# A graph network kernel: one-hot matrices from destinations read into all partitions, the first edge layer in halves, loads by pairs of chunks, a new order of the work

### What does this kernel compute?

```python
# first graph layer: rows of feat_out, taken at each edge's destination, weighted, summed by source
a_out = jax.ops.segment_sum(feat_out[dst] * ow[:, None], src, num_segments=N)

# second graph layer: an MLP over the 16 attributes of each edge
r = jax.nn.silu(edge_rbf @ M1)
r = jax.nn.silu(r @ M2)
r = jax.nn.silu(r @ M3)
tpw = (r @ M4).reshape(-1, 4, C)
```

### Which lines change?

The destinations are written once, as float32, into a new row `dst_row`. For each pair of chunks SyncE loads 256 of them into all 128 partitions (`dst_wide`), and one DMA, not two, brings the records of the pair; both offsets of a quad are read into registers together. VectorE compares `dst_wide` with a base that has the partition's number added and writes `whichT` directly, so the four transposes and ScalarE's copy of each quad are gone. The first MLP layer's four matmuls of 128 rows become four of 64 rows, on two halves of the partitions, into the two PSUM banks that have come free. ScalarE's row copy waits for VectorE's whole preparation of the quad. On TensorE and VectorE the order within a quad is new. The diff, cut to its core:

```diff
+                link(nc.vector.tensor_scalar(K.base[:, here], K.base[:, here], K.lane[:, :], None, ALU.add))
...
+        self.first = K.psum[:, 0:2, 0:2 * P].rearrange("p b (j t) -> p b j t", t=P)
...
         pe.wait_ge(self.attrT_ready, g + 1)
-        for j in range(4):
-            ins = self.nc.tensor.matmul(self.low[:, j * P:j * P + EP], self.m1[:, j, :], self.attrT, start=True, stop=True)
+        for j in range(2):
+            for half in range(2):
+                rows = slice(half * C, half * C + C)
+                ins = self.nc.tensor.matmul(self.first[:, half, j, 0:EP], self.m1[rows, 2 * half + j, :],
+                                            self.attrT[rows, :], start=True, stop=True)
         ins.then_inc(self.layer[0], 1)
...
-        self.nc.scalar.activation(self.hid[0].rearrange("p (j t) -> p j t", t=EP),
-                                  self.low.rearrange("p (j t) -> p j t", t=P)[:, :, 0:EP],
+        self.nc.scalar.activation(self.hid[0].rearrange("p (b j t) -> p b j t", b=2, t=EP), self.first[:, :, :, 0:EP],
                                   ACT.Silu).then_inc(self.acted[0], 1)
...
-        which = take(2, QUAD, P)
+        dst_wide = take(WIDE, 2, PAIR)
         whichT = take(2, QUAD * P)
...
             def turn(i):
                 for h in range(QUADS):
+                    n = i * QUADS + h
                     if not (isinstance(i, int) and i == 0 and h < RECS):
-                        sp.wait_ge(spread_out, (i * QUADS + h - RECS + 1) * QUAD)
-                    for c in range(QUAD):
-                        off = sp.value_load(K.tab[K.row["off"]:K.row["off"] + 1, bass.ds(i * SLOTS + QUAD * h + c, 1)],
-                                            min_val=0, max_val=EDGES)
-                        sp.dma_start(rec[:, h % RECS, c, :], records[bass.ds(off, P), :]).then_inc(rec_loaded[h % RECS], 16)
+                        sp.wait_ge(spread_out, (n - RECS + 1) * QUAD)
+                        hold(sp)
+                    if not (isinstance(i, int) and i == 0 and h < WIDE):
+                        sp.wait_ge(matched, n - WIDE + 1)
+                    hold(sp)
+                    for p, off in enumerate(offsets(nc, sp, K, i * SLOTS + QUAD * h)):
+                        sp.dma_start(dst_wide[:, h % WIDE, p, :], lanes_bc(dst_row[bass.ds(off, PAIR)])).then_inc(
+                            wide_loaded[h % WIDE], 16)
+                        sp.dma_start(rec[:, h % RECS, 2 * p:2 * p + 2, :],
+                                     records[bass.ds(off, PAIR), :].rearrange("(c p) w -> p c w", p=P)).then_inc(
+                                         rec_loaded[h % RECS], 16)
...
+            nc.vector.tensor_copy(W.spare, dst_i).then_inc(dst_ready, 1)
...
+                dve.wait_ge(wide_loaded[h % WIDE], LOAD * (QUADS // WIDE) * i + LOAD * (h // WIDE + 1))
+                if not (isinstance(i, int) and i == 0 and h < 2):
+                    dve.wait_ge(spread, n * 2 - 2)
+                TT(whichT[:, h % 2, :].rearrange("p (c e) -> p c e", e=P), dst_wide[:, h % WIDE, :, :].rearrange(
+                    "p a (m e) -> p (a m) e", e=P), bc(K.base[:, here].unsqueeze(2), [P, QUAD, P]), ALU.is_equal).then_inc(matched, 1)
                 dve.wait_ge(rec_loaded[r], LOAD * (QUADS // RECS) * i + LOAD * (h // RECS + 1))
                 if not (isinstance(i, int) and i == 0 and h < RECS):
                     dve.wait_ge(sent[h % RING], SENT * (QUADS // RING) * i + SENT * (h // RING - 1))
-                TT(local_all[:, here], rec[:, r, :, R_DST], K.base[:, here], ALU.subtract).then_inc(localised, 1)
+                nc.vector.scalar_tensor_tensor(local_all[:, here], rec[:, r, :, R_DST], K.lane[:, :], K.base[:, here],
+                                               ALU.add, ALU.subtract).then_inc(localised, 1)
                 nc.vector.tensor_copy(src_all.bitcast(I32)[:, here], rec[:, r, :, R_SRC].bitcast(I32))
                 nc.vector.tensor_copy(iw_all[:, here], rec[:, r, :, R_IW])
                 TT(shift[:, r, :], rec[:, r, :, R_PLACE], K.dump[:, (h * QUAD) % DUMPS:(h * QUAD) % DUMPS + QUAD],
                    ALU.subtract).then_inc(stepped, 1)
                 dve.wait_ge(localised, n + 1)
-                TT(which[:, h % 2, :, :], bc(K.count[:, 0:P].unsqueeze(1), [P, QUAD, P]),
-                   bc(local_all[:, here].unsqueeze(2), [P, QUAD, P]), ALU.is_equal).then_inc(matched, 1)
...
-                    j, q = ahead(i, h, 2)
-                    if not isinstance(j, int) or j < LAPS_X:
-                        if not (isinstance(j, int) and j == 0 and q < 2):
-                            dve.wait_ge(turned, j * QUADS + q - 1)
-                        prepare(j, q)
                     k = h // 2
                     if more(i, k, 0):
                         for p in (0, 1) if h % 2 == 0 else (2, 3):
                             mlp.dve_evacuate(dve, i, k, p)
                         if h % 2 and more(i, k, 4):
                             mlp.dve_attr(dve, i, k + 4)
+                    j, q = ahead(i, h, 2)
+                    if not isinstance(j, int) or j < LAPS_X:
+                        prepare(j, q)
...
+            act.wait_ge(dst_ready, 1)
+            act.dma_start(dst_row[0:EDGES].rearrange("(p c) -> p c", p=EP), W.spare).then_inc(dst_written, 16)
+            act.dma_start(dst_row[EDGES:EDGES + PAIR].rearrange("(p c) -> p c", p=1), far_row[:, :]).then_inc(dst_written, 16)
...
-            def turn_out(i, h):
-                act.wait_ge(turned, i * QUADS + h + 1)
-                nc.scalar.activation(whichT[:, h % 2, :], K.ps[h % 2][:, :], ACT.Copy).then_inc(turned_out, 1)
-
             def spread_of(i, h, p):
                 n = i * QUADS + h
                 if p == 0:
+                    act.wait_ge(prepared, n + 1)
...
-                    if not last:
-                        turn_out(*after)
...
-            def turn_which(i, h):
-                n = i * QUADS + h
-                pe.wait_ge(matched, n + 1)
-                if not (isinstance(i, int) and i == 0 and h < 2):
-                    pe.wait_ge(turned_out, n - 1)
-                for c in range(QUAD):
-                    ins = nc.tensor.transpose(K.ps[h % 2][:, c * P:(c + 1) * P], which[:, h % 2, c, :], K.ident[:, :])
-                ins.then_inc(turned, 1)
-
             def spread_pair(i, h, p, where):
                 n = i * QUADS + h
                 if p == 0:
-                    pe.wait_ge(turned_out, n + 1)
+                    pe.wait_ge(matched, n + 1)
...
                     where = buckets(nc, pe, K, "dst", i * SLOTS + QUAD * h)
                     spread_pair(i, h, 0, where)
-                    if more(i, k, 1):
-                        mlp.pe_layer23(pe, g + 1, h % 2)
-                    spread_pair(i, h, 1, where)
                     if h % 2 == 0:
+                        if more(i, k, 1):
+                            mlp.pe_layer23(pe, g + 1, 0)
                         if more(i, k, 0):
                             mlp.pe_weigh(pe, g, k, 0)
-                        turn_which(*after)
+                        spread_pair(i, h, 1, where)
                         if more(i, k, 2):
                             mlp.pe_layer1(pe, g + 2)
                         if more(i, k, 0):
...
                     else:
                         if more(i, k, 0):
                             mlp.pe_weigh(pe, g, k, 2)
-                        if not last:
-                            turn_which(*after)
+                        if more(i, k, 1):
+                            mlp.pe_layer23(pe, g + 1, 1)
+                        spread_pair(i, h, 1, where)
                         if more(i, k, 3):
...
+def offsets(nc, eng, K, at):
+
+    row = K.row["off"]
+    return nc.values_load_multi_w_load_instructions(
+        K.tab[row:row + 1, bass.ds(at, 2, 2)], engines=[eng.engine], min_val=0, max_val=EDGES,
+        skip_runtime_bounds_check_because="the offsets are clipped to the number of edges where they are made")[1]
+
+
+def lanes_bc(vec):
+
+    return vec.rearrange("(a d) -> a d", a=1).broadcast_to([P, vec.shape[0]])
...
-    records = nc.dram_tensor("records", [EDGES + P, REC], F32).ap()
+    records = nc.dram_tensor("records", [EDGES + PAIR, REC], F32).ap()
+    dst_row = nc.dram_tensor("dst_row", [EDGES + PAIR], F32).ap()
```

More of the change, by code:

```diff
@@ L236, in count_on_tensor @@
         PART = CHUNKS // 4
-        per = 3 if self.side == "dst" else 1
+        per = 4 if self.side == "dst" else 1
         for n in range(4):
@@ L442, in pe_attr @@
         pe.wait_ge(self.attr_ready, g + 1)
-        if not (isinstance(g, int) and g == 0):
-            pe.wait_ge(self.acted[0], g)
         self.nc.tensor.transpose(self.low[:, 0:EP], self.attr[:, k % 2, :],
@@ L601, in _ @@
                            allow_small_or_imprecise_dtypes=True)
+            nc.gpsimd.iota(K.lane[:, :], pattern=[[0, 1]], base=0, channel_multiplier=1,
+                           allow_small_or_imprecise_dtypes=True)
```

(46 more changed lines are left out.)

### What does the profiler show before the change?

The page is one execution under the profiler, slowest core; times in us unless marked ns, Lnnn a source line. Parts: engine busy times, 40 slices in busy tenths (PEclk is TensorE's granted clock), DMA queues, the critical chain, the costliest instruction groups (busy, mean ns, idle before and its releaser), DMA issues. The chain is left out here.

```text
span 11299.5 us, 158413 instructions
## 1 busy us (share of the span) xinstructions
PE 7639.6 (68%) x30911; PEld 5409.6 (48%) x30912; DVE 6103.5 (54%) x15358; ACT 3058.6 (27%) x9118; POOL 5184.2 (46%) x5011
## 2 busy tenths in 40 slices
PE   0255777777777757777777668996766667764284
PEld 0122444444444445556565336663555555553153
DVE  3795333333333346666666233335888888875413
ACT  0002444444444410000000122222555555541021
POOL 0002555555555567777777000003777777770000
PEclk9567898988889989999999888998999999997597
DMA  9612555555555556666666521005666666673212
GB/s 206 65 36 94 152 151 150 151 152 151 149 151 153 152 177 203 205 204 204 206 203 198 139 84 42 29 23 172 186 185 186 185 182 185 186 171 102 90 46 81
DMA packets 1380667, 1635.12 MB, mean 145 GB/s; under 512 B 560590, under 2 KB 1169664, under 8 KB 1353208
## 3 DMA queue, kind: packets, MB, share of 16 engines
q1 hardware_dynamic: 897725, 707.20, 22.4%
q0 software_dynamic: 241296, 667.87, 20.2%
q10 hardware_dynamic: 241448, 258.19, 7.2%
HBM read 1063.81 MB, written 604.08 MB: 148 GB/s over the span
## 5 line engine op out<-in xcount | busy, mean ns | idle before, releaser
L1699 POOL DMA_INDIRECT msg_got<-up,msg_index x1664 | 1879.4, 1129 | 2033.0 <-DVE msg_index L1711 1535.4
L837 POOL DMA_INDIRECT sent_rows<-exp_second_half x1664 | 1636.9, 984 | 2408.4 <-ACT exp_second_half L998 1991.7
L1210 POOL DMA_INDIRECT pair_got<-feat_in,pair_index x1664 | 1658.0, 996 | 551.7 <-issue 453.8
L1797 PE MATMUL psum<-msg_first,msg_same 128*128 128x256 f32 x3328 | 1112.8, 418 | 763.4 <-DVE msg_second L1736 733.4
L1778 ACT ACTIVATE msg_xsh<-msg_got,msg_row 128x64 f32<-128x64 f32 x4992 | 1236.8, 334 | 1214.1 <-DMA msg_got<-up,msg_index 1190.3
L529 DVE TENSOR_TENSOR exp_first_half<-psum,exp_second_half 125x512 f32<-125x512 f32 x800 | 553.5, 692 | 1799.5 <-PE psum L466 1797.9
L1099 PE MATMUL psum<-exp_fo,exp_second_half 128*128 x3328 | 1012.7, 433 | 694.7 <-ACT exp_second_half L987 578.2
L1286 PE MATMUL psum<-pair_got,pair_pick_in 128*128 128x256 f32 x3328 | 892.7, 415 | 552.4 <-DMA pair_got<-feat_in,pair_index 552.3
L1099 PEld LDWEIGHTS psum<-exp_fo,exp_second_half 128*128 128x128 f32 x3328 | 675.4, 214 | 1142.4 <-issue 1080.5
L1797 PEld LDWEIGHTS psum<-msg_first,msg_same 128*128 128x128 f32 x3328 | 648.3, 205 | 1012.9 <-DVE msg_acc L1743 856.4
L1797 PE MATMUL psum<-msg_second,msg_same 128*128 128x256 f32 x3328 | 1063.9, 403 | 0.0
(11 more groups left out here) (374 smaller groups left out, 11112.8 us busy)
## 6 DMA issues: line engine op xcount, KB each, us to landing
pair_sent<-sent_rows SPq DMA_DIRECT2D x208, 1056.0 KB
msg_row<-edge_w SPq DMA_DIRECT2D x1664, 132.0 KB
edge_w<-exp_first_half ACTq DMA_DIRECT2D x200, 1000.0 KB
sent_rows<-exp_zero SPq DMA_DIRECT2D x101, 264.0 KB, 4.9
exp_second_half<-records SPq DMA_DIRECT2D x1664, 4.0 KB
sent_rows<-exp_second_half POOLq DMA_INDIRECT x1664
pair_got<-feat_in,pair_index POOLq DMA_INDIRECT x1664
msg_got<-up,msg_index POOLq DMA_INDIRECT x1664
```

Source lines behind the costliest of these rows:

```text
L837: nc.gpsimd.indirect_dma_start(out=sent_rows[:, :], out_offset=bass.IndirectOffsetOnAxis(ap=place_i[:, h % RECS, c:c + 1], axis=0), in_=ou ...
L1210: nc.gpsimd.indirect_dma_start(out=got[:, QUAD * h + c, :], out_offset=None, in_=feat_in[:, :], in_offset=bass.IndirectOffsetOnAxis(ap=ind ...
L1699: nc.gpsimd.indirect_dma_start(out=got[:, QUAD * h + c, :], out_offset=None, in_=table[:, :], in_offset=bass.IndirectOffsetOnAxis(ap=index ...
L1797: ins = nc.tensor.matmul(K.ps[(2 * h + p) % 8][:, 0:DIM], same[:, h % 2, c, :], terms.rearrange("p k d -> p (k d)"), start=(n == 0 and k = ...
```

### How fast was the old version?

| quantity | value |
|---|---|
| median of three runs | 11305.58 us |
| profiled execution, its own time | 11301.09 us |
| its span | 11299.5 us |
| busy over the span: PE, DVE, ACT, POOL | 68%, 54%, 27%, 46% |
| ScalarE's weighted copies of the loop (L998), first and last start | 1015.1 and 4033.8 us |
| busy in 2500 to 3000 us: PE, PEld, DVE, ACT, POOL | 383.20, 244.03, 187.10, 219.33, 269.08 us |
| same stretch: granted TensorE clock, DMA share, GB/s | 0.90, 0.51, 152 |

### Faster or slower?

Run time went up by 1.7%.

The kernel after the change takes 11488.99 us (11487.63 to 11491.72, four runs) where the kernel before took 11300.94 us in the same comparison: a ratio of 1.0168, 95% interval 1.0155 to 1.0181. It is slower by 188 us. The profiled execution has a span of 11487.4 us.

The account below looks back on a forecast made before the run. ScalarE, blocked at its own DMA issues, was taken to bound the loop. Of 350 us removed 210 stay, longer blocking takes 60 to 130, leaving about 110 less some us outside: 11180 us, range 10900 to 11450.

Parts of the forecast that it names:

- ScalarE sets the pace: Expansion loop: ScalarE blocked 1044.9 us, 2.5 us a quad, issuing its own DMAs, while GpSimd and TensorE run dry.
- the queue full: ScalarE's blocked DMA issues in the loop look like a full queue and should grow with the DMA share.
- the mean DMA share of 0.51: Expansion loop before the change: DMA share 0.51 at 152 GB/s, expected to rise to 0.65 or so.
- 350 us removed from ScalarE: Expansion loop: ScalarE loses a copy of 0.61 us and its wait of 0.25 us a quad, 0.86 us together.
- 210 us: Expansion loop: what is left of the 350 us if two fifths stay with GpSimd's pace and the new order.
- 60 to 130 us: Expansion loop: taken back by ScalarE's longer blocked issues once the loop goes faster.
- 256 packets of 1 KB a quad: Expansion loop: two added broadcast loads a quad, 109 MB at 416 quads, 36 GB/s on top of 152.
- a tenth to a sixth of 1045 us: Expansion loop: fraction by which ScalarE's blocked issues grow, given as some 60 to 130 us.
- 110: Expansion loop: gain in us left after longer blocked issues, before some us outside the loop for writing destinations.
- The savings: Expansion loop, per quad: ScalarE 0.86 us less, TensorE four transposes or 0.66 us less, the halved layer perhaps 0.1 us.
- GpSimd's floor of 5.1 us a quad: Expansion loop: GpSimd's four sends take 3.9 us plus about 0.3 us between them each; 2110 us for the loop.
- The other side: Expansion loop: broadcast packets share engines with stores, blocked time grows 520 us against 350 removed; near 11480 us; slower, chance 0.24.

### Why was the prediction wrong?

The main cause of the loss is the traffic of the broadcast loads on five DMA engines that were already about full. The edge MLP's stores of 1000 KB have 125 partitions and run on five of the 16 DMA engines, as their closing packets of 4 bytes tell, one from each engine, five for each DMA. Those five set the pace of the loop, through ScalarE, which is held at its DMA issues. Two runs show it: with the stores and reloads cut so that they use 13 to 16 engines, the new kernel fell from 11489 to 10519 us, while cut in two with five engines each it took 11524. The change adds 109 MB of broadcast loads over all 16 engines, so over these five as well. With the loads left out of the new kernel it took 11228 us, with them 11489; put alone into the old kernel they took it from 11286 to 11456 us.

- **What bounds the loop.** The prediction said that ScalarE sets the pace, being blocked for 1045 us at its own DMA issues. Right in what it saw: the blocked time stands behind the idle time of TensorE and GpSimd, and with that time gone the loop went from 7.26 to 5.74 us a quad in the old kernel. It called the queue full, but it did not ask which engines are full, and priced the loads by the mean DMA share of 0.51.
- **The step that failed.** It counted 350 us removed from ScalarE, kept 210 us of it, and let the blocked time grow by only 60 to 130 us. The two terms are not independent. While its DMA queue holds the engine, work taken from it comes back as longer blocking: with the broadcast loads left out, and all the savings kept, blocked time rose from 1045 to 1334 us, and the kernel gained 58 us, not 210. The durations of ScalarE's DMA issues, summed over the loop, say the same: 1174 us before, 1560 with the savings alone, 1349 with the loads alone, 1765 with both. Of the 350 us, 100 were a wait for TensorE, and the new order brought another: ScalarE's wait for the edge MLP's matmuls rose from 67 us to 253, and to 215 without the loads.
- **The price of the loads.** The count, 256 packets of 1 KB a quad and 109 MB, was right: 152 GB/s became 178, though the share rose to 0.60, not to 0.65. Its price was mis-sized: 60 to 130 us were allowed for, and they cost 261 us in the new kernel and 171 in the old one. The allowance did not follow from its own fractions either: a tenth to a sixth of 1045 us is 104 to 174 us, which would have left some 70 us of gain, not 110. Each of the five engines gets, by an even share, 32 packets of 61 ns for every two quads, 1.9 us, of which the new kernel's loop shows 1.2 (7.60 against 7.02 us a quad) and the old one's 0.7 (7.62 against 7.26).
- **The savings.** That TensorE and ScalarE get less to do was right, and worth something once nothing else binds: with the stores and reloads cut into 112 and 13 partitions in both kernels, the new one took 10519 us and the old one 10663, a gain of 145 us. GpSimd's floor of 5.1 us a quad was right too: the new kernel then ran at 5.31.
- **The other side.** The sentence on how it could end slower named this mechanism, the broadcast packets sharing engines with the stores, and a time of 11480 us, 9 us from the measured one; a slower kernel got a chance of 0.24, and the range ended at 11450 us. That the time came so close is partly luck: it set 520 us of longer blocking, all from the loads, against 350 us removed. The issues did grow by 591 us, but 386 of these came with the savings alone.
- **Outside the loop.** The loop accounts for 144 of the 188 us. It starts 10 us later, with the copy and the store of the destinations; the old kernel with these and the loads put in began its loop 11 us later. The 34 us behind the loop lie in pieces of 3 to 14 us over the later stages, of which the diff touches none. The four runs of the kernel before lie 40 us apart themselves. No run tells the cause of the 34 us, and it is left open.

### What carries over to other kernels?

Where an engine is blocked at DMA issues, look at that queue before counting the engine's work: how many engines its DMAs use (the closing packets tell it, five here), and what else passes through those same engines. A mean DMA share of half can hide a few that are full, and then less work on the compute engines buys little (58 us here), while bytes added on those few engines by any other queue cost (171 to 261 us here). Cut the partitions so that each DMA spreads (125 as 112 and 13 took 970 us off this kernel, over six times what the change is worth at its best).

### What did the runs show of the hardware?

- A DMA of 125 partitions left five closing packets and ran on about five engines, and the pair of 112 and 13 left 14.4 to 14.6 a DMA on average. Cut by columns into two DMAs of 125 partitions it stayed on five. The Trainium skill's page "DMA: Bandwidth & Descriptors", section "Why a DMA increments its semaphore by 16 and not by 1", states the rule; the DMAs of SyncE and ScalarE that were counted agree with it: 16 for SyncE's loads into 128 partitions, 5 for 125, and (16 + 13) / 2 = 14.5 for the pair.
- The issue of a store took 0.3 us at the least and up to 12 us in the kernel after, and in one issue of 8.51 us ScalarE began its last instruction 0.4 us after the issue's start and the next one 0.2 us after its end. With 13 to 16 engines behind it the median was 0.42 us and the longest 1.48 us.
- TensorE's granted clock, the mean over 2500 to 3000 us between its levels of 1.2 and 2.4 GHz as a share of the upper, fell with the change from 0.90 to 0.84, with TensorE busy 348 us of the 500 after 383, and stood at 0.96 with 438 us busy where the stores were spread. The matmul with `fo` went with it, 434 to 453 ns in the mean. It did not set the pace: without the broadcast loads the clock was 0.85, and the loop was 96 us shorter than before at 0.90.
